# TensorE's instruction stream in a graph kernel: which branch stands first, where the bank's number is kept, one mask less

## The diff under test

Three edits in TensorE's stream. The test of the quad's word is turned round, so that the code of the steady quad is the first branch and the code with windows the second. The number of the sums' bank is no longer worked out from the window register before each tile; `carry` keeps it in a register `side`, which the tiles read. The word's last field is taken by a shift alone. Matmuls, semaphores and their order are unchanged.

```diff
@@ -864,9 +864,14 @@
+            side = pe.alloc_register("side")
+            pe.reg_mov(side, 0)
+
             def carry(n, j, k):
                 take(pe, hotx_ready)
                 q = pe.snap(k & 1).with_bounds(min_val=0, max_val=1)
+                pe.reg_mov(side, q)
                 nc.tensor.matmul(bank_c[:, bass.ds(q, 1), 0:FEAT].rearrange("p o f -> p (o f)"), hotx[:],
@@ -921,8 +926,8 @@
-            def parity(window):
-                return pe.snap(window() & 1).with_bounds(min_val=0, max_val=1)
+            def bank():
+                return pe.snap(side).with_bounds(min_val=0, max_val=1)
@@ -938,27 +943,28 @@
             def quad(s, g, word, enter, window, fetch):
                 ahead(s, 0)
                 fetch()
-                with pe.If(word > 0):
-                    for h in range(2):
-                        if h:
-                            ahead(s, 1)
-                        take(pe, prod_ready)
-                        for j in range(2):
-                            tile_sum(2 * s + h, j, parity(window))
-                            m = field(pe, word, 2 * h + j)
-                            with pe.If(m > 0):
-                                with pe.Fori(0, m):
-                                    entered(enter(), 2 * s + h, j)
-                                pe.nop()
-                    pe.nop()
-                with pe.Else():
-                    q = parity(window)
+                with pe.If(word < 1):
+                    q = bank()
                     for h in range(2):
                         if h:
                             ahead(s, 1)
                         take(pe, prod_ready)
                         for j in range(2):
                             tile_sum(2 * s + h, j, q)
+                    pe.nop()
+                with pe.Else():
+                    for h in range(2):
+                        if h:
+                            ahead(s, 1)
+                        take(pe, prod_ready)
+                        for j in range(2):
+                            tile_sum(2 * s + h, j, bank())
+                            last = (h, j) == (1, 1)
+                            m = pe.snap(word >> (FIELD * (QT - 1))) if last else field(pe, word, 2 * h + j)
+                            with pe.If(m > 0):
+                                with pe.Fori(0, m):
+                                    entered(enter(), 2 * s + h, j)
+                                pe.nop()
                     pe.nop()
```

## What the kernel has to compute

```python
weight = silu(edge_length_embedded @ W_fc1) @ W_fc2
w0, w1, w2, w3 = weight[:, :64], weight[:, 64:128], weight[:, 128:160], weight[:, 160:]
gs, gv = x1s[edge_src], x1v[edge_src]            # x1 = norm + relu + linear maps of the nodes
mid0a = w0 * gs * e_s
mid0b = w3 * (einsum('euc,ec->eu', gv, e_v) / SQRT3)
mid1a = w1[:, :, None] * gs[:, :, None] * e_v[:, None, :]
mid1b = w2[:, :, None] * gv * e_s[:, :, None]
agg = segment_sum(concat(mid0a, mid0b, mid1a, mid1b), edge_dst, n) / sqrt(16)
...                                               # two more linear maps, residual
```

## The kernel as it stood

| what | value |
|---|---|
| median of 3 runs | 2219.72 us (2218.79 to 2226.14) |
| the profiled execution | 2218.67 us, span 2216.9 us |
| granted TensorE clock | 0.995 |
| TensorE matmul (PE) | 2120.2 us busy, 96% |
| ScalarE (ACT) | 1846.5 us, 83% |
| VectorE (DVE) | 1740.7 us, 79% |
| GpSimd (POOL) | 1596.1 us, 72% |

### Its profile

The page is one execution under the profiler, slowest core; times in us unless marked ns, Lnnn a source line. Parts: engine busy times, 40 slices in busy tenths (PEclk is TensorE's granted clock), DMA queues, the critical chain, the costliest instruction groups (busy, mean ns, idle before and its releaser), DMA issues. The chain is left out here.

```text
span 2216.9 us, 65251 instructions
## 1 busy us (share of the span) xinstructions
PE 2120.2 (96%) x9843; PEld 1465.5 (66%) x9844; DVE 1740.7 (79%) x5511; ACT 1846.5 (83%) x7080; POOL 1596.1 (72%) x1595
## 2 busy tenths in 40 slices
PE   7989999999999999999999999999999999999998
PEld 7966665666666666666666666666666666666676
DVE  8957777777777777777778888787888888888887
ACT  5878888888888888888888888888888888888886
POOL 1057777777777777777777777777777777777774
PEclk9989999999999999999999999999999999999999
DMA  6522322233333333333333333333333333333333
GB/s 185 158 70 68 69 68 69 68 69 71 71 71 74 73 74 74 74 74 79 74 77 74 77 78 77 80 77 78 77 79 79 80 81 77 83 81 76 81 81 65
DMA packets 252613, 176.76 MB, mean 80 GB/s; under 512 B 147565, under 2 KB 223062, under 8 KB 252590
## 3 DMA queue, kind: packets, MB, share of 16 engines
q0 software_dynamic: 75792, 129.45, 23.8%
q1 hardware_dynamic: 147936, 30.87, 7.0%
q10 hardware_dynamic: 28862, 16.16, 2.5%
HBM read 160.24 MB, written 16.05 MB: 80 GB/s over the span
## 5 line engine op out<-in xcount | busy, mean ns | idle before, releaser
L402 POOL DMA_INDIRECT G<-x_table,idx x1568 | 1586.3, 1012 | 532.3 <-issue 388.6
L475 ACT ACTIVATE work<-bank_b,attr 128x96 f32<-128x96 f32 x6272 | 1511.5, 392 | 323.1 <-ACTq L224 297.8
L916 PE MATMUL bank_c<-work 128*128 128x384 f32 x3136 | 1184.6, 498 | 34.2 <-PEq L224 21.3
L916 PEld LDWEIGHTS bank_c<-work 128*128 128x128 f32 x3136 | 548.3, 190 | 344.2 <-issue 162.4
L836 PEld LDWEIGHTS bank_b<-wfc,hid 128*128 128x128 f32 x3148 | 545.2, 190 | 234.9 <-issue 83.6
L836 PE MATMUL bank_b<-wfc,hid 128*128 128x192 f32 x3148 | 647.0, 328 | 21.1 <-PEq L224 21.1
L745 DVE TENSOR_TENSOR work<-work,G 128x256 f32<-128x256 f32 x1568 | 594.0, 420 | 0.0
L739 DVE TENSOR_TENSOR dot<-G,work 128x192 f32<-128x192 f32 x784 | 280.0, 357 | 374.6 <-DVEq L224 321.8
L730 DVE TENSOR_TENSOR work<-iota_f,rel 128x256 f32<-128x256 f32 x785 | 327.9, 418 | 23.3 <-DVEq L224 21.8
L749 DVE TENSOR_REDUCE work<-dot 128x64 f32<-128x192 f32 x784 | 286.1, 365 | 0.0
L740 DVE TENSOR_TENSOR work<-G,work 128x192 f32<-128x192 f32 x784 | 277.0, 353 | 0.0
(11 more groups left out here) (88 smaller groups left out, 532.7 us busy)
## 6 DMA issues: line engine op xcount, KB each, us to landing
G<-x_table,idx POOLq DMA_INDIRECT x1568
lens<-in_len_T SPq DMA_DIRECT2D x396, 20.0 KB
xw<-in_x ACTq DMA_DIRECT2D x98, 80.0 KB
out<-outs ACTq DMA_DIRECT2D x97, 80.0 KB
xin<-in_x SPq DMA_DIRECT2D x13, 560.0 KB, 5.7
x_table<-nodes SPq DMA_DIRECT2D x13, 560.0 KB, 3.4
idx<-in_src_q SPq DMA_DIRECT2D x396, 2.0 KB
attr<-in_attr_q SPq DMA_DIRECT2D x394, 8.0 KB
```

Source lines behind the costliest of these rows:

```text
L402: pool.indirect_dma_start(out=G[:, n, j, :], out_offset=None, in_=x1, in_offset=bass.IndirectOffsetOnAxis(ap=idx[:, s, h * 2 + j:h * 2 + j ...
L475: op = nc.scalar.activation(wts[:, r, j, c, :], bank_b[h][:, col:col + MID], ACT.Copy, scale=attr[:, s, 2 * h + j, c:c + 1])
L916: op = nc.tensor.matmul(bank_c[:, bass.ds(q, 1), 0:FEAT].rearrange("p o f -> p (o f)"), hot[:, n, j, :], prod[:, n, j].rearrange("p c f -> ...
```

## Measured

Change in run time: -0.25%.

| kernel | median us | runs | lowest to highest |
|---|---|---|---|
| before | 2219.72 | 13 | 2216.66 to 2226.14 |
| changed | 2216.3 | 13 | 2211.23 to 2224.01 |

The ratio is 0.9975 with a 95% interval of 0.9964 to 0.9986, a gain of 0.25%, about 5.5 us (0.0025 x 2219.7), and by the interval between 3.1 and 8.0 us. The two medians themselves lie 3.4 us apart. The gain is clear of noise, and inside the band of 0.3%. The two profiled executions lie closer together than the medians do: spans of 2216.9 and 2215.8 us.

What follows compares the result with a forecast made beforehand. Early GpSimd's gathers were taken to set the pace, later GpSimd and TensorE together. The early 900 us give nothing, the later 1000 us 4.5 to 6.5 us: 2219.7 - 5.5 = about 2214 us, range 2200 to 2227 us.

Steps and rivals of the forecast that it cites:

- the two outcomes given 0.40: Faster by over 0.3% and within 0.3%, each given a chance of 0.40; slower was given 0.20.
- The gathers set the pace early, both engines share it late: Edge loop: early TensorE waits for products of GpSimd's gathers, about 1.26 us each; later, with more window ends, both set the pace.
- GpSimd soon takes over: Late in the loop: GpSimd itself waits only 25.3 us in 600 us, so only part of the exposed time is gained.
- A quad with windows loses some five small operations, and each window adds one: TensorE's stream: some five small operations fewer per quad with windows, one more per window; a steady quad loses one register operation.
- These are hidden while TensorE's queue is backlogged: TensorE's stream: the operations removed and added cost no time while matmuls are queued up; no size given.
- What is exposed is bounded by TensorE's PEq waits: TensorE's waits on its own sequencer, 8.1 us in 600 us late, some 13.5 us over the later 1000 us, cap the gain.
- a third to a half: Share of the 13.5 us of TensorE's waits on its sequencer that the change was given: 4.5 to 6.5 us.
- The steady quad's new jump at its end may cost 15 us: It meets the loop's jump back; 40 steady quads wait another 0.38 us each, about 2235 us; slower had chance 0.20.

## Afterwards

### Why the prediction was right, and where its evidence was not

**The time.** Forecast were 2214 us, 5.5 us below the kernel before; measured were 2216.3 us and a ratio of 0.9975, which is 5.5 us (3.4 us between the medians). The range of 2200 to 2227 us held it, and no change beyond 0.3% was one of the two outcomes given 0.40.

**The main cause of the measured outcome** is the register work taken out of TensorE's instruction stream in quads with windows: nine small operations each, which made the sequencer's way through such a quad 0.79 us shorter. With those edits alone, the branches left as they were, the kernel took 2210.55 us beside 2218.24 us (ratio 0.9970), as much as the whole change or more; with the branch order alone 2214.38 us (0.9987). With half of the gathers left out the order is the same and plainer: 2116.5 us before, 2097.9 us with the register edits alone, 2105.7 us with the branch order alone, 2100.2 us with both. Every edit here also moves the code behind it to other addresses; no run moves the code alone, so that this has no part in the few us is not shown. What speaks for the edits themselves is where the late starts went: at the steps right behind the edited code, and at the first sum of the quad behind one with windows.

**Why the two edits don't add up.** They cure the same late start. In the kernel before with half its gathers the first sum of a body's second quad, when that quad is steady, started late by 5.0 us in total, 4.9 us of it right behind a quad with windows; either edit alone takes this to 0.3 us or less, so the second finds nothing left. One takes operations out of the quad with windows, the other takes away the jump of 169 ns at its end. In the profiled executions the two edits alone saved 15.7 and 6.0 us and both together 16.3 us, 5.4 us less than their sum, and this step is worth 4.7 to 4.9 us. The other late start, from the sums of a quad's fourth tile to the first matmul of the window that it ends, is cured by the register edits alone: 3.6 us became 0.0 us, and 4.5 us with the branch order alone. With all gathers it is 5.0 us before, 0.4 us changed, 0.1 us with the registers alone and 4.6 us with the branch order alone, 23 windows each: 0.20 us per window, where the sequencer's way from the third tile's branch to the fourth's became 0.27 us shorter.

**"The gathers set the pace early, both engines share it late."** Right. Leaving out half of the gathers took 102 us off the kernel before (2218.2 to 2116.5 us); in the profiled executions 91 us came off the first 100 bodies of the loop and 13 us off the next 95. That run lightens GpSimd and the memory traffic together and doesn't say which of them it was. With all gathers the first 100 bodies took 1042.5 us before and 1043.8 us in the changed kernel: the early part gave nothing, as forecast. The kernel with the register edits alone won its time in those next 95 bodies, 1018.5 to 1010.0 us. The Trainium skill, page "Perfetto Trace Analysis", section "Optimization Strategy", says that the most contended engine of a kernel can change over time and that gaps are to be read within the stretch in question. The trace agrees: 91 us early against 13 us late from the same gathers.

**"GpSimd soon takes over."** Right, and larger than it was put. Freed from half the gathers the same change is worth 16.3 us (0.77%), against 5.5 us with all of them: about two thirds are given back to the gathers' pace. The profiled pair shows it. At three steps right behind edited code (from a fourth tile's sums to its window's first matmul, and to the first sum of a steady quad, in a body's first quad and in its second) matmuls started late by 42.9 us in total before and 25.5 us after; elsewhere, above all at a quad's second pair, which waits for products, lateness rose from 109.7 to 128.5 us.

**"A quad with windows loses some five small operations, and each window adds one."** Too small. It lost nine, as the copy of the window register ahead of each tile went too, and the window's start got no operation more: its fused one grew from 46 to 53 ns. The forecast priced neither the sequencer's way nor the jump at the end of a quad with windows, which the new branch order takes away.

**"These are hidden while TensorE's queue is backlogged."** True behind steady quads, wrong behind quads with windows. With half its gathers the kernel before kept TensorE 99.4% busy, and still its first sums came late behind quads with windows (4.9 us in 50 quads, against 0.1 us in 99 behind steady ones), and the change was worth 16.3 us.

**"What is exposed is bounded by TensorE's PEq waits", 8.1 us in 600 us late in the loop, 13.5 us over the later 1000 us.** This step was wrong. Those waits didn't fall at all, they rose to 12.0 us in the same 600 us, and they are no bound: the change was worth 16.3 us once half of the gathers were out of the way. A sequencer that falls behind by 0.1 to 0.3 us delays the next matmul's start, while the page still counts PE as busy, because the modelled end of the matmul before covers the gap: in one such window of the kernel before it was 1.54 us from the fourth tile's group of sums to the window's first matmul, 1.29 us in the changed kernel, and the trace puts no idle time ahead of either. The forecast's size came out right because the share it took, a third to a half of a sum of the wrong kind, happens to be near the third of 16.3 us that the gathers let through; that is luck.

**"The steady quad's new jump at its end may cost 15 us."** It didn't. With the branch order alone no kernel became slower, by 2.9 us (the ratio) with all gathers and 10.8 us (the medians) with half of them it became faster. The jump is there, 172 ns in each of 295 steady quads, but the test at the head fell from 208 to 77 ns or less, and the quads with windows lost their own jump of 169 ns. The time given for this case, 2235 us, also stood outside the forecast's range. Whether the new jump costs a little on top of the register edits (2100.2 against 2097.9 us) stays open; the intervals overlap. Also open is which of the two register edits counts for more, the kept bank or the dropped mask: they were tried together only. On the sequencer's way the bank's number is the larger part: tiles 1 to 3, which keep the mask, got 0.17 to 0.18 us shorter each, and the fourth, which lost it too, 0.27 us.

**On reading PE's busy share.** The changed and the unchanged kernel with half their gathers show TensorE 99.6% and 99.4% busy between 200 and 2000 us, with 8202 and 8134 matmuls in that time. The Trainium skill, page "Perfetto Trace Analysis", section "Identifying the Most-Contended Engine", warns that the busy share of matmuls isn't a measure of how near the engine is to its best, because they are pipelined; the trace agrees, as the count of matmuls moved by 0.84% and the busy share by 0.14%.

### What to carry to other kernels

When a change touches only an engine's control code, look for its worth in the spacing of that engine's starts, at the very steps behind the edited code, and compare each with the shortest spacing of the same pair; waits and busy shares of pipelined matmuls leave it out. Operations that stand between the last matmul of one group and the first of the next, as the test of a window does, are worth taking out first; two edits that shorten the same stretch of control code may each carry the gain that only one of them can have. Before putting a price on it, see which other engine is near its own pace: here the gathers took back two thirds.

### What the runs showed of the hardware that was not expected

In a quad's code TensorE's sequencer spends 29 or 36 ns on a plain register operation and 46 to 59 ns on the fused one of the bank's number, but starts them some 90 to 140 ns apart, so nine operations of 0.3 us in all were worth 0.79 us of its way. A compare and branch mostly took 65 to 85 ns where it went straight on and 169 to 223 ns where it jumped. Small as 0.27 us at the fourth tile is beside a quad of about 5 us, most of it (0.20 us) reached the matmuls where that tile ends a window. And reversing a branch, with the same instructions in both arms, moved the kernel by 10.8 us of 2116.5 us (6.0 us between the profiled executions) when TensorE set the pace.
